# The running sum of a chunk's exponentials starts with one add of its first two units and no copy

## The edit

In chunk 0 nothing changes in substance: its first unit is on the diagonal and is copied, the next ones are added. In chunks 1 to 3 the first unit is no longer copied into acc; the second unit's step adds the two probs buffers into acc and raises `summed` by two.

```diff
                             if u in FIRST:
                                 dve.wait_ge(den_made, n * GROUPS + (c // 2 + 1))
-                                v.tensor_copy(acc[c][:], probs[u % NP_BUF][:]).then_inc(summed, 1)
+                                if diag:
+                                    v.tensor_copy(acc[c][:], probs[u % NP_BUF][:]).then_inc(summed, 1)
+                            elif u - 1 in FIRST and c > 0:
+                                v.tensor_tensor(acc[c][:], probs[(u - 1) % NP_BUF][:], probs[u % NP_BUF][:],
+                                                ALU.add).then_inc(summed, 2)
                             else:
                                 dve.wait_ge(summed, n * NU + (u + NP_BUF))
```

## What the kernel has to compute

```python
att = jnp.einsum('bthl,bshl->bhts', qc, k) * SCALE
att = jnp.where(causal[None, None], att, -jnp.inf)
att = jax.nn.softmax(att, axis=-1)
y = jnp.einsum('bhts,bshl->bthl', att, v).reshape(Bv, Tv, N_HEAD * LATENT)
return y @ Wo + bo
```

## The kernel as it stood

| | |
|---|---|
| median of 3 runs | 1329.82 us (1328.87 to 1330.87) |
| the profiled execution | 1328.74 us, span 1327.0 us |
| PE matmul busy | 1220.2 us (92%) |
| DVE busy | 1044.8 us (79%) |
| ACT busy | 756.9 us (57%) |
| POOL busy | 367.0 us (28%) |
| chain that ended last | PE 69%, DVE 8%, issue 8%, ACT 7%, POOL 4% |
| granted TensorE clock | 0.987 of full speed |

### One profiled run, no edit

The page is one execution under the profiler, slowest core; times in us unless marked ns, Lnnn a source line. Parts: engine busy times, 40 slices in busy tenths (PEclk is TensorE's granted clock), DMA queues, the critical chain, the costliest instruction groups (busy, mean ns, idle before and its releaser), DMA issues.

```text
span 1327.0 us, 21438 instructions
## 1 busy us (share of the span) xinstructions
PE 1220.2 (92%) x6356; PEld 617.6 (47%) x6356; DVE 1044.8 (79%) x1285; ACT 756.9 (57%) x924; POOL 367.0 (28%) x377
## 2 busy tenths in 40 slices
PE   6999699998999998999999996999998998998997
PEld 5777433333233333369767772333333333332986
DVE  4876288988989889887878663888989889889774
ACT  3434176677777777662343424776767776777422
POOL 3152012433334234321011321233234334333110
PEclk9999899999999999999999997999999999999999
DMA  7043904154163251110220556064162342401101
GB/s 258 0 191 131 176 17 82 41 105 71 42 113 43 70 94 50 33 49 33 67 65 1 190 116 145 1 114 55 58 113 36 77 82 50 94 33 32 50 33 64
DMA packets 43302, 101.93 MB, mean 77 GB/s; under 512 B 10272, under 2 KB 18592, under 8 KB 36512
## 3 DMA queue, kind: packets, MB, share of 16 engines
q1 hardware_dynamic: 43232, 101.09, 33.3%
HBM read 58.87 MB, written 25.43 MB: 64 GB/s over the span
## 4 chain that ended last, share of the span: by engine, by line
PE 69%; DVE 8%; issue 8%; ACT 7%; POOL 4%; DMA 2%; POOLq 0%; DVEq 0%; ACTq 0%; SPq 0%
PE pc L548 33%; PE pa L535 7%; PE pd L486 6%; ACT probs L783 6%; PE pb L535 5%; POOL probs L885 3%; PE pd L557 2%; PE pc L660 2%; PE pd L474 2%; PE pc L460 2%; PE pb L451 2%; PE pb L505 2%; DVE acc L1127 2%; PE pc L505 1%; DVE stats L926 1%
## 5 line engine op out<-in xcount | busy, mean ns | idle before, releaser
L1127 DVE TENSOR_TENSOR acc<-acc,probs 128x1024 f32<-128x1024 f32 (+3 forms) x576 | 670.2, 1163 | 114.7 <-POOL probs L885 45.2
L548 PE MATMUL pc<-probs,vb 128*64 128x512 f32 (+3 forms) x2560 | 554.2, 549 | 15.7 <-POOL probs L885 12.5
L783 ACT ACTIVATE probs<-pa 128x1024 f32<-128x1024 f32 x320 | 300.9, 940 | 246.7 <-PE pa L535 228.3
L885 POOL TENSOR_SCALAR_AFFINE_SELECT probs<-probs 128x256 f32<-128x256 f32 x256 | 209.3, 837 | 588.4 <-ACT probs L783 587.7
L783 ACT ACTIVATE probs<-pb 128x1024 f32<-128x1024 f32 (+1 forms) x320 | 273.5, 855 | 38.3 <-PE pa L535 20.9
L548 PEld LDWEIGHTS pc<-probs,vb 128*64 128x64 f32 x2560 | 154.4, 137 | 271.4 <-issue 174.9
L535 PE MATMUL pa<-qs,ks 49*128 49x512 f32 (+1 forms) x640 | 155.0, 481 | 23.3 <-ACT probs L783 9.6
L535 PEld LDWEIGHTS pa<-qs,ks 49*128 49x128 f32 x640 | 60.4, 185 | 236.4 <-ACT probs L783 126.8
L535 PE MATMUL pb<-qs,ks 49*128 49x512 f32 (+2 forms) x640 | 121.6, 376 | 42.8 <-ACT probs L783 42.4
L535 PEld LDWEIGHTS pb<-qs,ks 49*128 49x128 f32 x640 | 61.4, 189 | 66.1 <-ACT probs L783 64.2
L875 POOL TENSOR_TENSOR slots<-slots,rden 128x2048 f32 x14 | 69.7, 4978 | 15.8 <-DMA rden<-rden_scratch 15.8
(11 more groups left out here) (132 smaller groups left out, 1380.1 us busy)
## 6 DMA issues: line engine op xcount, KB each, us to landing
vb<-slots SPq DMA_DIRECT2D x16, 1024.0 KB, 11.3
rden<-rden_scratch SPq DMA_DIRECT2D x32, 512.0 KB, 6.0
qs<-qk_scratch SPq DMA_DIRECT2D x96, 128.0 KB
ks<-qk_scratch SPq DMA_DIRECT2D x96, 128.0 KB
qk_scratch<-q_parts SPq DMA_DIRECT2D x8, 1024.0 KB, 4.1
qk_scratch<-k_parts SPq DMA_DIRECT2D x8, 1024.0 KB, 4.2
x_sb<-in_x SPq DMA_DIRECT2D x8, 512.0 KB, 3.5
out<-x_sb SPq DMA_DIRECT2D x8, 512.0 KB, 3.0
```

Source lines behind the costliest of these rows:

```text
L548: last = mm(pc[h * LAT:(h + 1) * LAT, c % 2, off:], vb[par][:, j, h * LAT:(h + 1) * LAT], probs[u % NP_BUF][:, h, off:], start=u in FIRST, ...
L783: A(probs[u % NP_BUF][:, :, off:], scores[u % 2][:, :, off:], ACT.Exp, scale=SCALE).then_inc(exped, 1)
L885: g.affine_select(out=tile, in_=tile, compare_op=ALU.is_ge, fill=0.0, base=0, pattern=[[0, 2], [1, P]], channel_multiplier=-1).then_inc(ma ...
L1127: v.tensor_tensor(a, a, probs[u % NP_BUF][:, :, off:], ALU.add).then_inc(summed, 1)
```

## On the chip

Change in run time: +0.23%.

The changed kernel took 1333.25 us (median of 20 runs, 1330.96 to 1334.36) against 1330.05 us: ratio 1.0023, 95% interval 1.0016 to 1.0030. It is slower by 3.2 us, a quarter of the 12.4 us that were forecast. The profiled execution took 1331.14 us.

What follows compares the result with a forecast made beforehand. PE, the busiest engine in attention, was taken to bound it, waiting for exponentials at chunk starts. Fourteen delays of 0.92 us make 12.9 us, less perhaps 0.5 us for DVE's shorter queue: slower by about 12.4 us, 1342.2 us, range 1332 to 1347.

Steps and rivals of the forecast that it cites:

- most of the removed DVE work is not on the path: Whole attention: 48 of 64 copies go, 33 us of DVE work, almost none of it on the path.
- the late release: Last chunk, fourteen head pairs: first unit's buffer comes free near 507.94, not 502.45; fifth unit's exponential waits until about 508.05.
- nothing takes the 0.92 us back: Last chunk: PE starts the sixth unit's scores 0.92 us later and runs continuously from there; 14 x 0.92 = 12.9 us.
- the end of the joint add: Last chunk beside POOL's scaling: the joint add is stretched to 5.2 us, from 502.76 to near 507.94.
- the sign: Whole kernel: slower, by about 12.4 us; chance of slower 0.84.
- The other side: Rival, same fourteen places: add keeps its 1.2 us, each gains PE's 1.10 us wait, about 1314 us; chance of faster 0.06.

## Looking back

### Why the prediction was wrong in size

**The main cause.** (Times below count from the start of the exponential of the last chunk's third unit; a pair beside which POOL scales nothing has its last one 15.98 us later.) The change costs 3.2 us because, in fourteen head pairs, the last chunk's first buffer is released by an add that POOL's scaling holds up. PE then waits about 1.0 and 0.4 us, and in five of the fourteen pairs of the profiled execution its granted clock falls to 1.2 GHz right behind, which makes the last exponential start at 19.40 and not at 17.74 us on average, about 1.6 us each, some 8 us in all. Against this stands a gain in all fourteen of 0.46 us up to the last exponential, of which 0.3 us reaches the next pair, some 4 us in all. With one unread product put into PE's idle time the low stretches vanished and the changed kernel took 1326.07 us, 0.26% *less* than the kernel before, while the same product made the kernel before 0.23% slower.

**Right: most of the removed DVE work is not on the path.** With the joint add in chunks 1 and 2 alone, 32 copies fewer, the time was the same (ratio 1.0001, 0.9991 to 1.0010).

**Right: the late release.** The forecast said that the fifth unit's exponential, free to run at 3.00 us after that of the third, would wait for the joint add behind POOL's scaling. It now starts at 4.89 to 5.12.

**Wrong: "nothing takes the 0.92 us back".** This is the step that made the forecast four times too large. The forecast held that PE, once late for the sixth unit's scores, works on without a pause, so that its delay becomes the chunk's. PE does reach these scores later (7.03 and not 6.59 in the pair looked at), and it does work on without a pause for ten microseconds. But in the kernel before it was not PE that set the chunk's end: DVE's queue of adds ran without a gap from the stretched add to the last units, the last exponential started at 18.20, 0.12 us after the add that frees its buffer, and PE waited 0.18 and 0.27 us among the last units. A delay of PE is used up there. The direct measurement is the kernel with the joint add kept and the copy put back into a tile that nobody reads any more. There the joint add ends at 5.40 to 5.55, as the forecast had it, and PE is the full 0.92 us late where the end is at 5.40; yet in the four pairs at full clock the last exponential starts at 18.27 to 18.42, 0.07 to 0.22 us later than before, and the next pair 0.19 to 0.35 us later. So 14 such places are worth 3 to 5 us and not 14 x 0.92 = 12.9 us. The list of waits hid this, since it put ACT's wait down to PE's matmuls, which ended 0.06 us after the add but, by the code, were not waited for.

**Wrong: the end of the joint add.** The forecast took the stretched add's end over from the kernel before, unchanged. In truth the copy that went away had been holding up POOL too: it ran from -0.77 to -0.07, the scaling started at -0.77 to -0.51 and was done only at 4.32. Without the copy it ends at 3.70 to 3.92, and so the add ends at 4.78 to 5.00 and not at 5.40. With the copy put back into an unread tile, the add ended at 5.4 to 5.55 again and pairs at full clock were 0.6 us longer than without it. The Trainium skill, SBUF — State Buffer, "Who interferes with whom", says that VectorE and GpSimd share one pair of ports as an exclusive lock: a copy takes it when it runs in a two-port mode, an add with two SBUF inputs contends with a GpSimd instruction that reads SBUF, and the order of issue decides who blocks. This case's traces agree: a copy that started 0.13 us behind the scaling took 4.97 us, and a scaling that started 0.01 us behind a copy took 5.10 and not 4.55.

This earlier end is where the gain comes from. From the stretched add's end to the last exponential it is 12.79 to 12.80 us in all fourteen pairs of the kernel before and 12.86 to 12.87 in all nine pairs of the changed kernel at full clock, so the chunk's end moves with the add's. The 0.07 us more are ACT and PE: in the changed kernel the last exponential starts 0.50 us behind the one ahead of it and 0.18 us behind the add that frees its buffer, so there the chain over PE and ACT, no longer DVE's queue, is the later of the two, by a few hundredths of a microsecond.

**Missing: the clock.** No term stood for PE's granted clock, since the kernel before loses it in no last chunk; yet the forecast itself made PE's idle time there longer. With both terms the sum is 14 x -0.29 = -4.1 us and 5 x 1.6 = +8 us, +3.9 us; the attention of the changed kernel's trace is 3.8 us longer than before, and the medians differ by 3.2 us. The granted clock of the changed kernel's runs, mostly 0.978 to 0.981 with a few above and below, is about what the profiled one had (0.980, against 0.987 before), so five low pairs are no oddity of the one trace. That the sign came out as forecast is luck: the clock, which the forecast did not have, makes the change a loss, and with the clock kept up by the unread product it was a gain.

**The other side.** The forecast's rival, that the add and the scaling "slide past each other" and each place gains 1.10 us, happened in part: the scaling, freed of the copy, ended earlier, and that was worth 0.46 us a pair up to the last exponential.

**What stays open.** Why five pairs of fourteen lose the clock and nine do not is not settled here. The length of the wait alone does not decide it: PE's first wait is 0.95 to 1.14 us long in the five and 0.91 to 1.12 us in the nine, and the second 0.41 to 0.42 us in all of them. The Trainium skill, TensorE: Matmul & The Clock Gate, "What's actually happening", says that a monitor of how busy the engine was recently sets the clock. That filler work kept the clock up agrees with it. Nor was it traced in detail where the difference between 0.46 us at the last exponential and 0.29 us at the next pair goes.

### What to carry to other kernels

Merging two steps saves the engine's time and delays the release of what the first step held: look for the place where the merged step is slowest, not at its usual length. To know what a delay costs, find the queue that sets the stage's end, and how much later than the others it is: here a delay of 0.92 us on PE moved the end by 0.07 us, because DVE's unbroken queue came last and PE had waits left at the end. A forecast that follows the delayed engine alone counts the delay in full. Where a wait of PE grows, even by half a microsecond, look at the granted clock behind it, and try a product that nobody reads in the gap; one such product was a gain here and three were a loss.

### What the runs showed of the hardware

- DVE's copy or add and POOL's scaling did not run side by side; the one that started second ended after the first. A 0.69 us copy took 4.97 us and an add of 1.22 us took 5.17 behind the scaling, with 0.5 and 1.1 us of that after the scaling's end, and the scaling took 5.10 and not 4.55 us behind a copy.
- PE's granted clock fell to 1.2 GHz in the midst of a busy kernel, behind idle times of only 1.14 and 0.41 us, in five places of fourteen, at about 1.6 us a time; one product of 1.04 us in the gap kept it at 2.4 GHz in all fourteen.
- Three float32 products of 128 x 512 into the same 32 columns of PE took 2.76 us, 0.43 us for each of six matmuls, while eight matmuls of the same width, spread over two column groups (L548), take 1.94 us, 0.24 us each.
